# Attention of a vision tower with tokens as rows: merged centred matrix, late 1/deviation, scan as a triangular matmul, plain fp32

**Profiler page.** One profiled execution on the slowest core, in us unless ns is written; L12 is line 12 of the kernel. 1 busy time (PEld: TensorE's weight loads), 2 busy tenths in 40 slices (PEclk: granted clock), 3 DMA queues, 4 the chain that ended last, 5 costly groups with the idle time before them and its releaser, 6 DMA issues.

```text
span 236.5 us, 4527 instructions
## 1 busy us (share of the span) xinstructions
PE 207.6 (88%) x1252; PEld 172.1 (73%) x1257; DVE 155.2 (66%) x337; ACT 119.7 (51%) x215; POOL 109.4 (46%) x114
## 2 busy tenths in 40 slices
PE   8999989596689657999999999999999999999910
PEld 3788576373556323878999999999999999999910
DVE  2787788989986999998765545455545555555300
ACT  4896568388578566052363334545543345444500
POOL 0000638989499949914176333344442323222250
PEclk9999999799999999999999999999999999999985
DMA  6999999322481001000043132222220222222122
GB/s 178 354 335 395 406 360 350 111 91 89 177 305 51 0 3 46 22 22 25 0 69 52 38 44 44 44 44 42 29 35 26 44 44 44 22 22 25 22 22 22
DMA packets 15868, 24.00 MB, mean 101 GB/s; under 512 B 1809, under 2 KB 12049, under 8 KB 15729
## 3 DMA queue, kind: packets, MB, share of 16 engines
q1 hardware_dynamic: 12064, 18.86, 23.2%
q0 software_dynamic: 3648, 4.98, 13.6%
q10 hardware_dynamic: 144, 0.01, 0.0%
HBM read 19.13 MB, written 4.72 MB: 101 GB/s over the span
## 4 chain that ended last, share of the span: by engine, by line
PE 60%; DVE 25%; DMA 5%; issue 3%; ACT 2%; POOL 2%; SPq 1%; DVEq 0%; POOLq 0%
PE bank L1008 14%; PE bank L1009 14%; PE bank L1010 14%; PE bank L1245 6%; DMA out_rows<-y_w,scatter_idx 3%; DVE scan_out L646 2%; DVE xn L619 2%; DVE stats L606 2%; DMA w_raw<-in_w 2%; PE bank L1028 2%; PE bank L1029 2%; PE bank L1217 1%; PE bank L1023 1%; DVE gate L655 1%; DVE hpre L936 1%
## 5 line engine op out<-in xcount | busy, mean ns | idle before, releaser
L370 POOL DMA_INDIRECT out_rows<-y_w,scatter_idx x19 | 30.3, 1593 | 65.3 <-ACT y_w L540 57.1
L1008 PE MATMUL bank<-w2e_hi,hT_hi 128*128 x152 | 44.5, 293 | 0.0
L936 DVE TENSOR_TENSOR hpre<-bank,be_bc 128x512 f32<-128x512 f32 x38 | 26.0, 691 | 26.7 <-PE bank L1010 24.8
L1010 PE MATMUL bank<-w2e_hi,hT_lo 128*128 x152 | 43.0, 283 | 0.0
L1009 PE MATMUL bank<-w2e_lo,hT_hi 128*128 x152 | 43.0, 283 | 0.0
L581 DVE TENSOR_TENSOR hT_lo<-hT_raw,hT_hi 128x512 fp32r<-128x512 f32 x38 | 26.1, 692 | 15.5 <-ACT hT_hi L533 15.4
L1008 PE MATMUL bank<-w1e_hi,xg_hi 128*128 x76 | 30.4, 400 | 1.5 <-DVE xg_lo L581 1.5
L1009 PE MATMUL bank<-w1e_lo,xg_hi 128*128 x76 | 29.8, 392 | 0.0
L1010 PE MATMUL bank<-w1e_hi,xg_lo 128*128 x76 | 29.7, 391 | 0.0
L287 POOL TENSOR_TENSOR w1e_lo<-w1e_raw,w1e_hi 128x256 fp32r<-128x256 f32 x32 | 27.6, 899 | 4.5 <-ACT w1e_hi L379 4.5
L1009 PEld LDWEIGHTS bank<-w2e_lo,hT_hi 128*128 128x128 f32 x152 | 29.1, 192 | 0.0
(11 more groups left out here) (210 smaller groups left out, 423.0 us busy)
## 6 DMA issues: line engine op xcount, KB each, us to landing
w1e_raw<-in_we SPq DMA_DIRECT2D x4, 1024.0 KB, 12.6
w2e_raw<-in_we SPq DMA_DIRECT2D x4, 1024.0 KB, 11.9
x_raw<-in_xT SPq DMA_DIRECT2D x12, 256.0 KB, 4.9
be_bc<-in_be SPq DMA_DIRECT2D x1, 2048.0 KB, 8.5
out_rows<-h SPq DMA_DIRECT2D x2, 512.0 KB, 5.2
xn_rows<-xn SPq DMA_DIRECT2D x2, 512.0 KB, 3.1
w_raw<-in_w SPq DMA_DIRECT2D x6, 128.0 KB, 4.4
rw_raw<-in_rw SPq DMA_DIRECT2D x1, 512.0 KB, 6.6
```

Source lines behind the costliest of these rows:

```text
L370: nc.gpsimd.indirect_dma_start(out=out[:, :], out_offset=bass.IndirectOffsetOnAxis(ap=scatter_idx[:, j:j + 1], axis=0), in_=y_w[:, j % 2, ...
L936: V.tensor_tensor(hpre[:, par, n * 512:(n + 1) * 512], bank[4 + n][:, :], be1_bc[:, bass.ds(e, 1), n * 512:(n + 1) * 512].squeeze(1), ALU. ...
L1008: T.matmul(dst, st_hi, mv_hi, start=first, stop=False)
L1010: return T.matmul(dst, st_lo, mv_hi, start=False, stop=last)
```

**Old kernel.**

| what | value |
|---|---|
| time, median of 3 runs | 239.79 us (239.14 to 240.95) |
| profiled execution, own time | 238.27 us |
| profiled execution, span | 236.5 us |
| busy TensorE (PE) | 207.6 us, 88% |
| busy VectorE (DVE) | 155.2 us, 66% |
| busy ScalarE (ACT) | 119.7 us, 51% |
| busy GpSimd (POOL) | 109.4 us, 46% |
| mean granted TensorE clock | 0.977 |

**Task.**

```python
h = silu(patches @ W1 + b1) @ W2 + b2
n = layernorm(h)                      # (n - mean) / sqrt(var + 1e-5)
u = (n @ B_w.T) @ C_w.T
# exclusive scan over the 16 tokens of an image: s[t] = sum_{i<t} decay**i * u[i]
gate = sigmoid(n @ gate_w.T + gate_b)
h = h + gate * s
n = layernorm(h)
rh = gelu(n @ rW1 + rb1)              # router
probs = softmax(rh @ rW2 + rb2)       # top 2 of 4 experts
out = h + sum_e weight_e * (gelu(n @ We1[e] + be1[e]) @ We2[e] + be2[e])
```

**Change tried.** Attention keeps tokens as rows. Before the tokens arrive, B_w is centred over the features and multiplied with C_w into one 256x256 matrix, and the gate's matrix is centred too; both stand side by side as `wcat`. The embedded h (not normalised) is transposed and multiplied with `wcat`, one plain fp32 matmul of 512 columns per group and half of the features (`project`), and the 1/deviation of each token is applied afterwards on VectorE, with the powers of the decay. The scan becomes a matmul with a block triangular matrix of ones (`sum_up`), and the sum lands with tokens as rows, so nothing is transposed back. Sigmoid becomes a Tanh, with the half folded into the powers. Second layer, attention and logits are plain fp32 without splits; the embedding, the router's first layer and the experts keep theirs. The logits come out with tokens as rows. In every engine's list half 0 goes first: its attention stands between pieces of half 1's embedding, its router between pieces of half 1's attention, and half 1's residual, second normalisation and router follow behind half 0's choice of experts. Most calls of `keep_warm` (matmuls on zeros) go. The diff, cut to its core:

```diff
+            def hT1_copy(k):
+
+                for c in range(DC):
+                    act.wait_ge(hT1_done, DC * k + c + 1)
+                    nc.scalar.activation(hT1[:, k, c, :], bank[T1B[k][c]][:, :], ACT.Copy).then_inc(hT1_ok, 1)
+
+            def gates(g):
+
+                act.wait_ge(gate_in_ok, g + 1)
+                nc.scalar.activation(gate[:, g, :], bank[PB[g]][:, 0:D], ACT.Tanh, scale=0.5).then_inc(gate_ok, 1)
...
+            table(2, ACT.Gelu)
             normalise(0)
+            w1e_high(2, 0)
             xT_high(0)
...
+            hT1_copy(1)
...
+            router(0)
+            gates(4)
+            router(1)
...
+            normalise(1)
+            w2e_high(2, 0)
+            xT_high(1)
...
+            def project(g):
+
+                dve.wait_ge(proj_done, g + 1)
+                if g % 4 == 0:
+                    dve.wait_ge(rstd_ok, 2 * (g // 4) + 1)
+                b = bank[PB[g]]
+                V.scalar_tensor_tensor(weighted[:, g, :], b[:, D:2 * D], rstd[:, g:g + 1], pt[:, :], ALU.mult,
+                                       ALU.mult).then_inc(weighted_ok, 1)
+                V.scalar_tensor_tensor(b[:, 0:D], b[:, 0:D], rstd[:, g:g + 1], gb_bc[:, :], ALU.mult,
+                                       ALU.add).then_inc(gate_in_ok, 1)
+
+            def residual(b):
+
+                dve.wait_ge(summed_done, b + 1)
+                dve.wait_ge(gate_ok, 2 * b + 2)
+                acc = bank[SB[b]][:, :].rearrange("p (g n) -> p g n", g=2)
+                then(V.scalar_tensor_tensor(acc, pair_of(gate, b), 1.0, acc, ALU.add, ALU.mult))
+                V.tensor_tensor(pair_of(h, b), acc, pair_of(h, b), ALU.add).then_inc(h2_ok, 1)
...
+            V.scalar_tensor_tensor(wcat[:, :, 0:D], bank[6][:, 0:D].unsqueeze(1).broadcast_to([P, DC, D]), -1.0 / D,
+                                   gw_raw[:, :, :], ALU.mult, ALU.add).then_inc(gw_ok, 1)
...
+            dve.wait_ge(cst_in, 32)
+            embedded(0)
+            deviation(0)
...
+            dve.wait_ge(row_in, 32)
+            dve.wait_ge(pt_ok, 1)
+            project(0)
+            project(1)
+            project(2)
+            residual(0)
+            project(3)
+            residual(1)
+            dve.wait_ge(h2_ok, 2)
+            deviation(0)
+            embedded(1)
+            shifts(0)
+            deviation(1)
             xT_low(0)
-            embedded(1)
...
+            project(6)
             choose(0)
             count_up(0, mask_a_ok)
-            rh_low(4)
+            residual(2)
+            project(7)
+            residual(3)
+            dve.wait_ge(h2_ok, 4)
+            deviation(1)
             first_positions()
+            shifts(1)
             first_slots()
+            xT_low(1)
             first_tiles()
             for part in range(2):
...
+            def set_up():
+
+                pe.wait_ge(ones_ok, 1)
+                pe.wait_ge(attn_in, 48)
+                for c in range(DC):
+                    ins = T.matmul(bank[6][:, 0:D], ones[:, :], gw_raw[:, c, :], start=c == 0, stop=c == DC - 1)
+                ins.then_inc(columns_done, 1)
+                pe.wait_ge(bw_ok, 1)
+                for c in range(DC):
+                    ins = T.matmul(bank[7][:, c * D:(c + 1) * D], bw_mid[0:S, c * P:(c + 1) * P], cw_raw[0:S, :],
+                                   start=True, stop=True)
+                ins.then_inc(merged_done, 1)
...
+                            ins = T.matmul(bank[(4, 5, 2, 3)[b]][:, g % 2 * D:(g % 2 + 1) * D], h1[:, k, c, rows(g % 4)],
+                                           w2_raw[:, c, :], start=c == 0, stop=c == DC - 1)
...
+                for c in range(DC):
+                    ins = T.matmul(bank[PB[g]][:, :], hT1[:, k, c, rows(g % 4)], wcat[:, c, :], start=c == 0,
+                                   stop=c == DC - 1)
+                ins.then_inc(proj_done, 1)
+
+            def sum_up(b):
+
+                pe.wait_ge(weighted_ok, 2 * b + 2)
+                T.matmul(bank[SB[b]][:, :], lower[:, :], weighted[:, 2 * b:2 * b + 2, :].rearrange("p g n -> p (g n)"),
+                         start=True, stop=True).then_inc(summed_done, 1)
+
+            def logits(n):
+
+                k, rc = divmod(n, RC)
+                pe.wait_ge(rh_ok, n + 1)
+                for g in range(GH):
+                    ins = T.matmul(bank[2 * k][:, g * E:(g + 1) * E], rh[rc][:, rows(g)],
+                                   vec[:, V_RW2 + rc * E:V_RW2 + (rc + 1) * E], start=rc == 0 and g == 0,
+                                   stop=rc == RC - 1 and g == GH - 1)
+                ins.then_inc(rh_used, 1)
+
...
             keep_warm(10)
             for k in range(KC):
                 embed(0, k)
-            for k in range(3):
-                embed(1, k)
-            pe.wait_ge(wsm_ok, 1)
+            set_up()
+            embed(1, 0)
             second_layer(0)
-            for k in range(3, KC):
-                embed(1, k)
+            embed(1, 1)
             pe.wait_ge(cst_in, 32)
-            keep_warm(10, 0)
+            transpose_h(0)
+            turn_powers()
+            embed(1, 2)
+            project(0)
+            project(1)
+            project(2)
+            sum_up(0)
+            project(3)
+            embed(1, 3)
+            sum_up(1)
+            embed(1, 4)
+            embed(1, 5)
+            second_layer(1)
             transpose_xn(0)
-            keep_warm(2, 4)
-            second_layer(1)
-            pe.wait_ge(wsm_ok, 5)
-            b_proj(0)
-            gate_proj(0, 0)
-            gate_proj(0, 1)
-            c_proj(0)
-            keep_warm(3, 6)
-            transpose_xn(1)
-            keep_warm(3, 6)
-            b_proj(1)
-            gate_proj(1, 0)
-            turn_back(0)
-            gate_proj(1, 1)
-            c_proj(1)
-            keep_warm(8, 0)
-            transpose_xn(2)
-            keep_warm(8, 4)
-            turn_back(1)
-            pe.wait_ge(rw1_ok, 1)
+            transpose_h(1)
             router(0)
             router(1)
+            project(4)
             router(2)
             logits(0)
+            project(5)
             router(3)
             logits(1)
-            transpose_xn(3)
             logits(2)
+            project(6)
+            logits(3)
+            sum_up(2)
+            project(7)
+            pe.wait_ge(mask_a_ok, 1)
+            T.matmul(bank[0][:, 0:E], cst[:, C_TRI:C_TRI + P], incl[:, 0, :, GH - 1], start=True, stop=True)
+            T.matmul(bank[0][:, E:2 * E], cst[:, C_ONES:C_ONES + P], incl[:, 0, :, GH - 1], start=True,
+                     stop=True).then_inc(counts_a_done, 1)
+            sum_up(3)
+            transpose_xn(1)
             router(4)
-            logits(3)
-            router(5, lambda: turn_logits(0))
+            router(5)
+            logits(4)
             router(6)
-
-            pe.wait_ge(mask_a_ok, 1)
-            T.matmul(bank[7][:, 0:E], cst[:, C_TRI:C_TRI + P], incl[:, 0, :, GH - 1], start=True, stop=True)
-            T.matmul(bank[7][:, E:2 * E], cst[:, C_ONES:C_ONES + P], incl[:, 0, :, GH - 1], start=True,
-                     stop=True).then_inc(counts_a_done, 1)
+            logits(5)
             router(7)
-            logits(4)
+            logits(6)
             keep_warm(8, 3)
 
             for a in range(2 * GH):
                 pe.wait_ge(onehot_a_ok, a // GH + 1)
                 ins = T.matmul(bank[0][:, 0:NAP], ohlo_a[:, a, :], tabrhs_a[:, a, :], start=a == 0, stop=a == 2 * GH - 1)
             ins.then_inc(table_a_done, 1)
-            logits(5)
-            logits(6)
             logits(7)
-            turn_logits(1)
             keep_warm(8, 3)
```

More of the change, by code:

```diff
@@ L70, in tower @@
     w1_lo = place("w1_lo", [KC, D], 120, f32r)
[L72 to L76, removed]
-    powers = place("powers", [DC, SEQ], 207.25)
[L79 to L83, removed]
+    wcat = place("wcat", [DC, 2 * D], 128)
+    powers = place("powers", [DC, SEQ], 207.25)
+    pt = place("pt", [D], 203.75)
+    gb_bc = place("gb_bc", [D], 204.75)
+    lower = place("lower", [P], 206.75)
+    rh = [place(f"rh{i}", [HT], 160.75 + 2 * i) for i in range(RC)]
     be1_bc = place("be1_bc", [E, HID], 128)
@@ L104, in tower @@
     rw1_lo = place("rw1_lo", [DC, R], 156.75, f32r)
[L105 to L115, removed]
+    w2_raw = place("w2_raw", [DC, D], 164.75)
+    gw_raw = place("gw_raw", [DC, D], 166.75)
+    bw_raw = place("bw_raw", [D], 168.75)
+    bw_mid = place("bw_mid", [D], 169.75)
+    cw_raw = place("cw_raw", [D], 170.75)
+    bw_sum = place("bw_sum", [1], 152.65625)
     h = place("h", [G, D], 171.75)
     xn = place("xn", [G, D], 179.75)
[L120 to L124, removed]
+    weighted = place("weighted", [G, D], 179.75)
+    h1 = place("h1", [2, DC, HT], 187.75)
+    gate = place("gate", [G, D], 187.75)
+    hT1 = place("hT1", [2, DC, HT], 195.75)
+    power_cols = place("power_cols", [DC, P], 199.75)
+    ones = place("ones", [P], 200.75)
```

(203 more changed lines are left out.)

229 lines of the change are left out of this document (69 added, 160 removed).

**Predicted.** TensorE bounds the expert stage, VectorE the part ahead; half 0 gains 11 us, half 1 loses it, fewer logit steps return about 1 us. Experts start about 2 us later: 242 us, between 234 and 248.

**After the run.** Change in run time: +3.9%.

The change makes the kernel slower: 248.36 us (median of 4 runs, 247.59 to 250.69) against 239.46 us for the kernel before; the ratio is 1.039, with a 95% interval of 1.029 to 1.049. (The ratios leave out the few executions that ran over 1.5% longer than the fastest of their kernel, at a lower clock; the profile of the held block is of such an execution, whose clock fell once more after 120 us, and only its rows ahead of that are read.)

The account below looks back on a forecast made before the run.

Parts of the forecast that it names:

- the start of the experts: First expert tile, behind half 1's logits and choice: forecast at 95 to 96 us, about 2 us later than before.
- The expert stage keeps TensorE full: From about 110 us on, the experts fill TensorE unchanged, so the kernel's end moves with the experts' start.
- Plain fp32 costs about 0.9 us for 512 columns: Attention's projections and second layer on TensorE: estimated from 16 matmuls of 60 columns in 1.71 us; about 25 us altogether.
- half 0's logits are known at about 63 us: End of half 0's router: logits at about 63 us where they were at 74.5, a gain of 11 us.
- Half 1 gives this back: Half 1's chain stands behind half 0's choice: router from about 80 us to 90, first table of slots at about 90.
- The strongest way to the other side: Half 1's chain hides better between half 0's steps: logits end at 83, kernel takes 234 us; no separate chance given.

Follow-up runs that it names:

- held block: The kernel after the change, with one wait added: GpSimd's eight subtractions start only when VectorE's choice for half 1 is done; 243.38 us, ratio 1.017 (1.0135 to 1.0205).

**Why the prediction was wrong.**

The prediction was 242 us, slightly slower, with at most 248; measured were 248.4 us, a loss of 3.9%. The direction held, the size did not: 2 us were forecast and 9 measured. The step that failed is the start of the experts, forecast at 95 to 96 us: it came at 101.3, since half 1's choice of experts took 8.0 us and not the 4 of the kernel before.

The main cause of the measured outcome is the place of half 0's table of slots (from which the gathers of the first expert tiles take their indices) in TensorE's list, behind half 1's router. It keeps GpSimd waiting 15 us for the first gather, so that GpSimd's eight subtractions behind the gathers fall onto VectorE's choice of experts for half 1, and the first expert tile starts late and on a TensorE that has dropped to half its clock. With the table's eight matmuls alone moved ahead of that router the kernel took 239.0 us, 1.003 of the kernel before (0.999 to 1.007); with the subtractions then pushed back onto the choice, it took 244.4 us, 1.023 (1.018 to 1.028).

| station (us) | before | after | table moved |
|---|---|---|---|
| half 0's choice begins | 74.9 | 63.9 | 62.9 |
| first gather begins | 87.3 | 90.8 | 78.6 |
| GpSimd's eight subtractions | 90.6 to 96.2 | 94.1 to 99.5 | 81.1 to 86.6 |
| half 1's logits are done | 89.3 | 91.2 | 90.8 |
| half 1's choice begins | 89.4 | 92.8 | 91.7 |
| first low part of the experts | 93.4 | 100.7 | 93.3 |
| first expert matmul | 94.0 | 101.3 | 93.9 |
| second table begins | 113.7 | 122.8 | 115.1 |
| span | 236.5 | 245.8 | 238.0 |

From these stations the 9.1 us by which the second table moved add up (one execution of each kernel): half 1's logits were done 1.9 us later, which is close to the 2 us that were forecast; the choice began another 1.5 us later, because VectorE still had 2.35 us of low parts of expert weights to do, which stand behind the table's indices in its list; the choice took 3.9 us longer, 8.0 in place of 4.1; and the first expert tile, at the low clock, took 1.8 us longer (4.84 in place of 3.09 us).

The moved table does not only undo this. Half 1's choice still begins 2.4 us later than in the kernel before, and that is made up by a choice of 1.6 us in place of 4.1, since the kernel before pays for the meeting too. Whether that kernel would gain as much by moving its own eight subtractions away was not tried.

Point by point:

- *The expert stage keeps TensorE full and moves the end one for one with its start.* Held: the second table began 9.1 us later, the span was 9.3 us longer.
- *Plain fp32 costs about 0.9 us for 512 columns, and half 0's logits are known at about 63 us, 11 us earlier.* Held: 0.86 us (each recorded as two matmuls), and half 0's choice began at 63.9 us.
- *Half 1 gives this back; its router runs from about 80 to 90 us and the table comes at about 90.* Held: 77.9 to about 88, and the table at 89.5.
- *The experts start at 95 to 96.* This step failed; they started at 101.3. It carried over the length of half 1's choice from the kernel before, about 4 us, less a step. The choice took from 92.8 to 100.7, 8 us, because VectorE's small subtraction stood still for 5.99 us beside GpSimd's eight subtractions (the block). With the block held until the choice was done, the same subtraction took 0.17 us and the time fell to 1.017 of before (1.0135 to 1.0205). The kernel before had the same meeting in a milder form: there, too, the block began within the choice (90.6 us), and the choice took 4.1 us where it takes 1.6 us undisturbed (with the table moved). The prediction read those 4.1 us as work. It saw that the table would stand at 90 us, but did not ask what else waits for the table.
- *Nothing was said of the clock.* The change drops about half of the matmuls on zeros that fill TensorE's gaps, 29 in place of 60. TensorE then waited 6 us for half 1's normalised rows and another 5 us ahead of the experts, and the granted clock fell to 0.55 in 70 to 80 us and 0.75 in 100 to 110 us; the first expert passes took 0.43 us in place of 0.23. With zero matmuls in these gaps the clock was 1.00 and the time fell to 1.017 of before (1.009 to 1.024). That this cost and that of the meeting simply add up is not shown: the one run that took both away (the subtractions ahead of the gathers, and zero matmuls) met another stall and stood at 1.013. With the table moved the clock still fell to 0.50 in 70 to 80 us, but ahead of the experts TensorE waited only 0.27 us, and the first expert tile ran at 2.4 GHz.
- *The strongest way to the other side, half 1's chain hidden better, 234 us.* It did not come, and even with the table moved, the 11 us that half 0 gains bring nothing: the low part of the first expert tile stands behind half 1's choice in VectorE's list in each of these kernels. How far it would go if that choice stood behind the first tile was not tried, nor the moved table with zero matmuls.

On the meeting of the two engines the Trainium skill, "SBUF — State Buffer", section "Who interferes with whom", says that a VectorE instruction with two SBUF inputs contends with a GpSimd instruction that reads SBUF, and that a reduction does not. The traces agree: with the subtractions pushed back onto the choice, two-input operations grew from about 0.2 to 0.7 us, while the reduction among them stayed at 0.16 us. (The comparison that makes the mask, with one tensor as input, grew as well, from 0.18 to 0.46 us; two inputs do not explain that.) The same page of the Trainium skill says, in "SBUF: two separate sides", that the pair of ports which the two engines share is held for one whole instruction; the 5.99 us span eight of GpSimd's instructions of about 0.68 us, so here the measurement goes further than the page.

**What to carry to other kernels.**

When a step is moved in one engine's list, follow all that waits for it, on engines off the critical path too: here GpSimd's block moved with the table and landed on the one stretch where VectorE alone decided the next start. A small operation whose duration varies between two places of the same trace (0.17 and 5.99 us) is a wait, not work; look at what the neighbouring engine does in that time before carrying its length over. And an early half is worth nothing while the next stage starts behind the late half, as half 0's 11 us show here.

**What the runs showed of the hardware that was not expected.**

- A VectorE subtraction of two SBUF tensors waited for GpSimd's whole block: 5.99 us in the kernel after and 6.01 us with zero matmuls added, against turns of about 0.7 us in the kernel before and in the run with the block pushed back. In both long cases the operation began while GpSimd was finishing a gather, half a microsecond before the block (93.58 and 94.06 us in the kernel after); in the run with the block pushed back, the block began first (90.84 us, the first two-input operation at 91.20). But the kernel before took turns although its first slow operation began during a gather, too. What decides between the two stays open.
- A gather's issue on GpSimd with nothing behind it did not slow VectorE: with the block held, the same subtraction took its 0.17 us (at 94.67 us) during the second gather's issue (94.18 to 95.14 us).
